# Masks and division moved to VectorE, gathered scores by DMA, a split setup, slot orders per engine, and constant matmuls ahead of TensorE's waits

### Which function is being tuned?

```python
x = x + ga * _L0_attn_ref(h, ...)          # local keys and gathered keys share one softmax
attn = jax.nn.softmax(scores.astype(jnp.float32), axis=-1).astype(v.dtype)
...
sim = jnp.where(mask, -jnp.finfo(sim.dtype).max, sim)   # windowed layers, twice
attn = jax.nn.softmax(sim, axis=-1)
...
x = x + ga * _L1_attn_ref(h, ...)
x = x + gb * _L1_ffn_ref(h, ...)
```

### What was edited?

- The mask matmuls and the identity matmuls of the gathered scores are gone. DMA writes gathered scores straight into the probability tile. VectorE adds the mask with one `tensor_tensor_reduce` for each head (sum into SBUF and row maximum), and ScalarE exponentiates in place in SBUF. The score banks are free for the next unit at `u_bias` instead of `u_exp`.
- The multiplication by the reciprocal moves from GpSimd to VectorE.
- The setup is split: the streams start behind the packed load and the modulation, and the absorbed weights and tables are computed at given slots.
- Each engine has its own order of slots.
- `keep_busy` issues matmuls of a constant bf16 tile (128x128 against 128x256), of which nothing is read, into free PSUM ahead of waits of TensorE. `BUSY` gives their numbers; the digits, in base 36, add up to 823 and 952 for the two streams, 1775 in all.

```diff
-def slot_order():
+TURNS = {
+    "pe": ("51311111234223414111111111212111311111112111211111111111222211111111211111122111111211122111111112121121121111"
...
+}
+
+
+def slot_order(engine):
...
-    for turn in TURNS:
+    for turn in TURNS[engine]:
...
                         sp.wait_ge(*at("gsc_saved", 16 * (n + 1)))
+                        if n == 0 and r > 0:
+                            sp.wait_ge(*at("y_stored", 0))
                         for t in range(GP):
                             own = score_scratch[s, n, :].rearrange("(t h g u r) -> t u g h r", t=GP, h=H, g=16, u=GP)
-                            sp.dma_start(m.gsa[p0 + t:p0 + LW:GP, T, :, :], own[t, t]).then_inc(sig(f"gsc_back{T}{s}"), 16)
+                            sp.dma_start(m.probs_a[T][p0 + t:p0 + LW:GP, :, keys(T):], own[t, t]).then_inc(sig(f"gsc_back{T}{s}"), 16)
...
-            for dst, src in loads:
-                sp.dma_start(dst, src).then_inc(sig("weights_loaded"), 16)
-            for dst, src in rows:
+            sp.dma_start(delta_row, A["raw_delta"].to_broadcast([P, DR // 2])).then_inc(sig("delta_loaded"), 16)
+            sp.dma_start(delta_col, A["delta_col"]).then_inc(sig("delta_loaded"), 16)
+            for dst, src in packed_loads:
+                sp.dma_start(dst, src).then_inc(sig("packed_loaded"), 16)
+            sp.dma_start(mem[0].x_tok, A["x"][0, :, :].rearrange("(t p) d -> p t d", p=P)).then_inc(sig("x_loaded0"), 16)
+            sp.dma_start(wmod, A["wmod"]).then_inc(sig("wmod_loaded"), 16)
+            for dst, src in absorb_loads:
+                sp.dma_start(dst, src).then_inc(sig("absorb_loaded"), 16)
+            sp.dma_start(mem[1].x_tok, A["x"][1, :, :].rearrange("(t p) d -> p t d", p=P)).then_inc(sig("x_loaded1"), 16)
+            for dst, src in table_rows:
                 n = dst.shape[-1] if len(dst.shape) == 2 else dst.shape[1] * dst.shape[2]
                 flat = dst if len(dst.shape) == 2 else dst.rearrange("p a n -> p (a n)")
-                sp.dma_start(flat, src.to_broadcast([P, n])).then_inc(sig("weights_loaded"), 16)
-            for s in range(NS):
-                sp.dma_start(mem[s].x_tok, A["x"][s, :, :].rearrange("(t p) d -> p t d", p=P)).then_inc(sig(f"x_loaded{s}"), 16)
+                sp.dma_start(flat, src.to_broadcast([P, n])).then_inc(sig("table_loaded"), 16)
+            for dst, src in table_loads:
+                sp.dma_start(dst, src).then_inc(sig("table_loaded"), 16)
             for dst, src in late_loads:
                 sp.dma_start(dst, src).then_inc(sig("late_loaded"), 16)
...
+BUSY = [("70389000008c45784400023000075521452014424b424c168500016002472010b41238c287295080309c957341210200100050c0040002"
...
+            busy = iter(BUSY[s])
...
+        still = mean_mat[:, :].bitcast(BF16)
...
+            def keep_busy(to):
+
+                for _ in range(int(next(busy), 36)):
+                    mm(to, still[:, 0:P], still, start=True, stop=True)
+
             def ln_center(n, src):
                 mm(bank[1][:, 0:L], center_mat[:, :], src, start=True, stop=True).then_inc(*one("ln_center"))
 
             def ln_var(n):
+                keep_busy(bank[2][:, 0:L])
                 pe.wait_ge(*at("ln_squared", n + 1))
                 mm(bank[2][:, 0:L], mean_mat[:, :], m.sq, start=True, stop=True).then_inc(*one("ln_var"))
...
             def att_scores(u):
 
                 T, half = u // 2, u % 2
-                n, w = keys(T), keys(T) + RANKS
+                n = keys(T)
                 if u == 0:
                     pe.wait_ge(*at("gath_evac", 12))
-                    pe.wait_ge(*at("gsa_zero", 1))
                 else:
-                    pe.wait_ge(*at("u_exp", u))
-                for j in range(2):
-                    mm(bank[j][:, 0:2 * w], ident_bf[:, :], bc(mask_a_bf[:, 160 * T:160 * T + w], 1, 2), start=True, stop=False)
+                    pe.wait_ge(*at("u_bias", u))
                 for i in range(2):
                     for j in range(2):
                         rows_ = slice(DH * j, DH * j + DH)
-                        mm(bank[j][:, w * i:w * i + n], m.qaT[rows_, 2 * half + i, cols(T)], m.kaT[rows_, key_cols(T)],
-                           start=False, stop=False)
-                pe.wait_ge(*at(f"gsc_back{T}", 64 * (1 + T)))
-                for j in range(2):
-                    last = mm(bank[j][:, 0:2 * w].rearrange("p (i n) -> p i n", i=2)[:, :, n:], ident[:, :],
-                              m.gsa[:, T, 4 * half + j:4 * half + 4:2, :], start=False, stop=True)
+                        last = mm(bank[j][:, n * i:n * i + n], m.qaT[rows_, 2 * half + i, cols(T)], m.kaT[rows_, key_cols(T)],
+                                  start=True, stop=True)
                 last.then_inc(*one("u_mm"))
 
             def turn_probs(g, u, probs, tail):
 
                 T = u // 2
-                pe.wait_ge(*at("u_prob", 4 * g + u + 1))
                 if u > 0:
                     pe.wait_ge(*at("u_pt_act", 4 * g + u))
+                keep_busy(bank[2][:, 0:L])
+                pe.wait_ge(*at("u_prob", 4 * g + u + 1))
...
-                    pe.wait_ge(*at("u_exp", 4 * l + u + 4))
-                for j in range(2):
-                    mm(bank[j][:, 0:2 * n], ident_bf[:, :], bc(mask_w_bf[:, P * T:P * T + n], 1, 2), start=True, stop=False)
+                    pe.wait_ge(*at("u_bias", 4 * l + u + 4))
                 for i in range(2):
                     for j in range(2):
                         rows_ = slice(DH * j, DH * j + DH)
                         last = mm(bank[j][:, n * i:n * i + n], m.qT[rows_, 2 * half + i, cols(T)],
-                                  m.kT[rows_, 2 * half + i, key_cols(T)], start=False, stop=(i == 1))
+                                  m.kT[rows_, 2 * half + i, key_cols(T)], start=True, stop=True)
...
+                if i == order.index((0, "N0b")):
+                    absorb()
...
-                            ins = act.activation(m.probs_a[T][:, 4 * half + h, :], bank[h % 2][:, w * (h // 2):w * (h // 2) + w],
-                                                 ACT.Exp, bias=nb[s][:, i, h:h + 1], scale=SCALE_A, accum_out=ls[s][:, i, h:h + 1])
+                            probs = m.probs_a[T][:, 4 * half + h, :]
+                            ins = act.activation(probs, probs, ACT.Exp, bias=nb[s][:, i, h:h + 1], scale=SCALE_A,
+                                                 accum_out=ls[s][:, i, h:h + 1])
...
-            def recips(g, u):
+            def normed(g, u, probs, tail):
                 dve.wait_ge(*at("u_exp", 4 * g + u + 1))
-                dve.reciprocal(rl[s][:, u, :], ls[s][:, u, :]).then_inc(*one("u_recip"))
-
-            def maxima(u, w):
-                src = ps[:, 4 * s:4 * s + 2, 0:2 * w].rearrange("p j (i n) -> p i j n", i=2)
-                st.link(dve.tensor_reduce(mx[s][:, u, :].rearrange("p (i j) -> p i j", j=2), src, AX.X, ALU.max))
+                st.link(dve.reciprocal(rl[s][:, u, :], ls[s][:, u, :]))
+                part = probs[:, :, 0:P]
+                ins = dve.tensor_tensor(part, part, bc(rl[s][:, u, :], 2, P), ALU.mult)
+                if u >= 2:
+                    ins = dve.tensor_tensor(tail.rearrange("p (h n) -> p h n", h=4), probs[:, :, P:WMAX],
+                                            bc(rl[s][:, u, :], 2, WMAX - P), ALU.mult)
+                if g == 0:
+                    part = probs[:, :, keys(u // 2):]
+                    ins = dve.tensor_tensor(part, part, bc(rl[s][:, u, :], 2, RANKS), ALU.mult)
+                ins.then_inc(*one("u_prob"))
+
+            def maxima(u, n, masked, mask, least):
+                for h in range(4):
+                    ins = dve.tensor_tensor_reduce(masked[:, h, 0:n], bank[h % 2][:, n * (h // 2):n * (h // 2) + n], mask,
+                                                   1.0, least(h), ALU.add, ALU.max, mx[s][:, u, h:h + 1])
+                st.link(ins)
...
-                        recips(0, i - 1)
+                        T, half = (i - 1) // 2, (i - 1) % 2
+                        normed(0, i - 1, m.probs_a[T][:, 4 * half:4 * half + 4, :], m.tail_a[half])
                     if i < 4:
+                        T, half = i // 2, i % 2
+                        n, probs = keys(T), m.probs_a[T][:, 4 * half:4 * half + 4, :]
+                        if i == 0:
+                            dve.wait_ge(*at("late_masked", 1))
+                        if half == 0:
+                            dve.wait_ge(*at(f"gsc_back{T}", 64 * (1 + T)))
+                        st.link(dve.tensor_reduce(mx_gathered[s][:, i, :], probs[:, :, n:], AX.X, ALU.max))
                         dve.wait_ge(*at("u_mm", i + 1))
-                        maxima(i, keys(i // 2) + RANKS)
+                        maxima(i, n, probs, mask_a_bf[:, P * T:P * T + n], lambda h: mx_gathered[s][:, i, h:h + 1])
...
+                if i == order.index((0, "F1")):
+                    absorbed()
+                if i == order.index((0, "F2")):
```

(128 more changed lines are left out.)

205 lines of the change are left out of this document (112 added, 93 removed).

### Where does the old version spend its time?

The page is one execution under the profiler, slowest core; times in us unless marked ns, Lnnn a source line. Parts: engine busy times, 40 slices in busy tenths (PEclk is TensorE's granted clock), DMA queues, the critical chain, the costliest instruction groups (busy, mean ns, idle before and its releaser), DMA issues. The chain is left out here.

```text
span 1631.8 us, 26756 instructions
## 1 busy us (share of the span) xinstructions
PE 1309.1 (80%) x10226; PEld 881.1 (54%) x10226; DVE 816.4 (50%) x2202; ACT 900.7 (55%) x2266; POOL 459.9 (28%) x596
## 2 busy tenths in 40 slices
PE   4677888779787887877988798787798888887786
PEld 4455555447565564544665555554575556454465
DVE  2453555636444537456356355455456552744633
ACT  1333557466564366744884355654676435664485
POOL 0331334212234233230034333421015423423002
PEclk9977798999797989979999799799999798898999
DMA  7102000000012100000001110000001210000000
GB/s 255 39 22 57 18 5 1 1 4 1 8 43 65 22 13 1 1 1 5 1 24 46 51 26 5 1 1 1 5 7 46 63 29 6 1 1 1 1 1 7
DMA packets 41854, 36.02 MB, mean 22 GB/s; under 512 B 31296, under 2 KB 35904, under 8 KB 40192
## 3 DMA queue, kind: packets, MB, share of 16 engines
q1 hardware_dynamic: 41728, 34.33, 7.1%
HBM read 25.30 MB, written 7.44 MB: 20 GB/s over the span
## 5 line engine op out<-in xcount | busy, mean ns | idle before, releaser
L1033 ACT ACTIVATE arena<-ps 128x512 f32<-128x512 f32 (+6 forms) x560 | 260.5, 498 | 323.1 <-PE ps L539 40.8
L1747 POOL TENSOR_TENSOR arena<-arena,small 128x512 f32<-128x512 f32 x96 | 99.8, 1039 | 241.2 <-DVE small L1365 240.8
L1778 POOL TENSOR_TENSOR arena<-arena 128x512 f32<-128x512 f32 x64 | 81.2, 1270 | 302.2 <-DVE arena L1387 302.0
L1369 DVE TENSOR_REDUCE small<-ps 128x4 f32<-128x512 f32 (+3 forms) x96 | 83.2, 867 | 158.2 <-PE ps L567 87.5
L1230 ACT ACTIVATE arena<-ps,small 128x192 f32<-128x192 f32 (+1 forms) x256 | 121.0, 492 | 40.3 <-DVE small L1555 40.3
L578 PE MATMUL ps<-packed,arena 128*128 128x128 f32 x384 | 77.7, 336 | 37.6 <-POOL arena L1747 15.0
L1603 DVE TENSOR_REDUCE small<-ps 128x4 f32<-128x1024 f32 x64 | 75.4, 1219 | 41.3 <-PE ps L918 41.0
L1504 DVE TENSOR_TENSOR gath<-ps,rank_tab 96x512 f32<-96x512 f32 x96 | 63.6, 684 | 51.0 <-PE ps L527 50.6
L708 PE MATMUL ps<-w_experts,arena 128*128 128x128 f32 x544 | 70.4, 281 | 17.1 <-DVE arena L1656 10.2
L578 PEld LDWEIGHTS ps<-packed,arena 128*128 128x128 f32 x384 | 50.6, 168 | 59.4 <-POOL arena L1747 18.8
L1656 DVE TENSOR_TENSOR arena<-arena,ps 128x512 f32<-128x512 f32 x64 | 42.2, 685 | 80.2 <-ACT arena L1321 63.3
(11 more groups left out here) (288 smaller groups left out, 3068.3 us busy)
## 6 DMA issues: line engine op xcount, KB each, us to landing
idxb<-idx_scratch SPq DMA_DIRECT2D x8, 1536.0 KB, 6.3
score_scratch<-arena SPq DMA_DIRECT2D x24, 256.0 KB
w_experts<-in_experts SPq DMA_DIRECT2D x3, 1088.0 KB, 14.8
w_wqkv<-in_wqkv SPq DMA_DIRECT2D x1, 1536.0 KB, 9.1
arena<-score_scratch SPq DMA_DIRECT2D x96, 16.0 KB, 2.0
arena<-arena SPq DMA_DIRECT2D x96, 16.0 KB, 1.8
arena<-in_x SPq DMA_DIRECT2D x8, 128.0 KB, 2.2
out_x<-arena SPq DMA_DIRECT2D x8, 128.0 KB, 1.9
```

The lines of the kernel that those rows point to most:

```text
L1033: return act.activation(dst, src, ACT.Copy)
L1369: st.link(dve.tensor_reduce(mx[s][:, u, :].rearrange("p (i j) -> p i j", j=2), src, AX.X, ALU.max))
L1747: ins = pool.tensor_tensor(part, part, bc(rl[s][:, u, :], 2, P), ALU.mult)
L1778: ins = pool.tensor_tensor(own, own, turned, ALU.add)
```

### What were the times without the change?

| what | value |
|---|---|
| time, median of 3 runs (lowest, highest) | 1629.91 us (1624.84, 1638.72) |
| profiled execution: its time, its span | 1633.54 us, 1631.8 us |
| TensorE matmul busy | 1309.1 us, 80% of the span, 10226 instructions |
| VectorE busy | 816.4 us, 50% |
| ScalarE busy | 900.7 us, 55% |
| GpSimd busy | 459.9 us, 28% |
| mean granted TensorE clock of the core | 0.9 of full speed |

### Faster or slower?

The edit saved 5.0% of the run time.

The changed kernel took 1553.8 us, median of 4 runs (1548.75 to 1555.12), beside 1634.32 us for the kernel before. The ratio is 0.9504 with a 95% interval of 0.9443 to 0.9565: some 80 us, or 5%, faster. The profiled execution has a span of 1547.0 us and a mean granted clock of 0.967, where before it was 1631.8 us and 0.900.

A forecast was written before the change was run, and what follows sets the result against it. TensorE was taken to bound the long middle. Matmuls -50, fillers +30, clock -65, banks and chain -10, setup -15 and VectorE +10 summed to -100 us, so 1530 us, range 1465 to 1605.

The forecast's parts named there:

- The split setup: Setup: ScalarE and GpSimd do nothing from 30 to 40 us; starting the streams behind the first loads saves about 15 us.
- The matmuls taken off TensorE: TensorE's work: removing mask matmuls (52 us) and gathered-score matmuls (29 us) saves 50 of these 81 us.
- banks that come free earlier and the chain without GpSimd: Softmax chain: banks freed one step earlier and one engine less in the chain save 10 us.
- VectorE's load: VectorE: masked maxima and division add some 120 us to its 751, leaving it under TensorE; 10 us of delay charged.
- The fillers and the clock: Long middle: a higher clock saves 65 of up to 130 us; 1775 fillers mostly fall into waits, costing 30 us.
- the thin stretch from 895 to 900 us: Sign in the middle: TensorE busy 1.88 of 5 us, the next 5 us wholly at clock 0.50.
- the total of 100 us: Whole kernel: all savings less all charges, 100 us off, giving 1530 us.
- The other side: Fillers miss waits at half clock, VectorE releases most waits: about 1660 us; slower by over 1% had chance 0.07.

### Why the time came out where it did

**The main cause.** A list of slots for each engine in place of one common list is worth 45 us of the 80. With the one list of the kernel before on all engines and no fillers the kernel took 1612.08 us, with a list for each engine and no fillers 1566.86 us, all else equal. In this kernel every engine takes its instructions in the order of its list, so with one common list for two streams an engine that has nothing to do for the next slot waits even where the other stream's slot is ready for it. With their own lists TensorE's wait for the normed keys of GpSimd fell from 53.7 us (32 waits) to 8.2 us (11 waits), and its idle time from 362.2 to 328.2 us at nearly the same clock. TensorE's new list does not give this by itself: with all five engines on it and no fillers the wait for the keys is as short as 13.4 us, but TensorE waits 26.5 us for the rotated queries and 13.7 us for a table of the gathering, against 2.7 and 2.5 us with a list for each, and the kernel took 1622.58 us. So this list pays when the other engines have lists of their own. Whether another common list could come near it is not shown.

**The split setup** was put at 15 us. With both orders and fillers undone the first projection started at 28.57 us, in the changed kernel at 25.64 us, before at 48.91 us: 20 to 23 us. In the kernel with both undone this head start stays to the end: the same projection of the last round starts at 1233.2 us there and at 1254.8 us before, 21.6 us earlier. The term was right in its mechanism and a little small.

**The matmuls taken off TensorE** were put at 50 us of their 81, with 10 more for banks that come free earlier and the chain without GpSimd, less 10 for VectorE's load. This step failed. With masks, gathered scores, division and setup changed and neither orders nor fillers, the kernel took 1612.08 against 1638.6 us, 26.5 us less (20 to 39 by the interval of the ratio), of which the setup is 20.3 (48.91 to 28.57 us). About 6 us are left by the medians, and 1.6 by the profiled spans, where 50 were forecast. TensorE's busy time did fall, from 1309.1 to 1247.7 us, but its idle time rose from 322.7 to 362.2 us. The forecast took 50 of the 81 us because TensorE is idle a fifth of the time, and a busy share of 80% does not say that. In place of it the runs show a chain through several engines. TensorE's waits for free score banks did fall, from 26.9 to 14.7 us, but its waits for ScalarE's copies out of PSUM in attention rose from 18.2 to 60.9 us and those for the keys from 42.8 to 53.7 us. A masked maximum on VectorE is now four operations of 285 to 415 ns on average and four accumulator reads of 82 ns for each unit, instead of one reduction of 867 ns, in front of every exponential, and ScalarE's waits for VectorE ahead of the exponentials rose from 86.0 to 98.6 us. That this longer step is what makes ScalarE's copies late, and so ate the removed matmuls, is argued from the rows; no run had the masks alone, or the gathered scores alone, put back. For the division there is a run, under the one common list and with fillers: with it back on GpSimd the kernel took 1615.14 instead of 1618.5 us, no difference.

**The fillers and the clock** were put at 35 us net, 65 won by the clock and 30 paid in delays. This term was too large as well. The price of a filler was near (0.14 us forecast, 275.1/1773 = 0.155 us measured), and the clock did rise, on one chip from 0.903 without them to 0.962. The time fell there by 7.8 us, and with the one common list it did not fall (1618.5 us with fillers, 1612.08 without). TensorE's real work, counted over all matmuls but the fillers, took 1159.4 us with them and 1235.6 us without, 76.2 us less. But the time in which TensorE was idle or had only fillers rose from 1566.7 - 1235.6 = 331.1 us to 1557.6 - 1159.4 = 398.2 us, and of the 76.2 us the profiled span kept 9.1. The real work still had to wait for other engines: the wait of the gathered attention's scores for VectorE was 23.1 us without fillers and 23.1 us with them. How much of the loss is such waiting, and how much is fillers that stood in front of work that was ready, no run tells apart.

The Trainium skill, page "TensorE: Matmul & The Clock Gate", section "Terms", prices throttled time at that time times (1 - K/N), where K/N is the granted share. A mean clock of 0.903 over 1566.7 us and of 0.962 over 1557.6 us would be about 304 and 118 us at half speed, so by its rule, as an estimate, 93 us less. TensorE's real work fell by 76.2 us, not far from that, and the kernel's time by 7.8 us: here the penalty is one on TensorE's own time and not on the path to the end.

That activity holds the clock up is shown by the fillers themselves: nothing but matmuls without use was added, and the mean granted clock rose from 0.903 to 0.962. A single fall can be followed in windows of the kernel before:

```profile
885.00:890.00 5.00, 3.67 (x18) 2.00 (x17) 4.00 (x20) 0.00 (x0) 4.12 (x7) 0.97 0.19 49
890.00:895.00 5.00, 4.31 (x55) 3.34 (x54) 2.06 (x14) 2.74 (x7) 0.00 (x0) 0.69 0.10 18
...
905.00:910.00 5.00, 4.80 (x27) 2.91 (x26) 1.16 (x2) 1.14 (x4) 1.40 (x2) 0.50 0.57 211
910.00:915.00 5.00, 3.38 (x15) 1.82 (x14) 0.46 (x3) 2.31 (x9) 2.21 (x4) 0.50 0.02 3
915.00:920.00 5.00, 5.00 (x30) 4.41 (x29) 3.10 (x6) 2.59 (x10) 0.21 (x1) 0.50 0.00 0
920.00:925.00 5.00, 3.71 (x45) 1.94 (x44) 1.78 (x4) 2.61 (x6) 3.09 (x4) 0.95 0.09 15
```

Half speed (1.2 GHz) held wholly from 900 to 920 us, and behind the fully busy stretch from 915 to 920 us the clock was back at 0.95. The forecast laid the fall to the thin stretch from 895 to 900 us, where TensorE was busy 1.88 of 5 us; the rows show that it had begun before, at a clock of 0.69 from 890 to 895 us. The same page, section "What's actually happening", says that the throttled state is the default and activity releases it; by that, the trace agrees.

**The orders** had no term in the forecast, and they were the largest part, 45 us. None of the rows that it drew on speaks of them, but the trace of the kernel before has one that does: TensorE's largest wait, 42.8 us in 26 times, was for a 1.04 us operation of GpSimd on the keys. So it is luck in good part that the total of 100 us came near the measured 80: about 85 us of terms that gave 14 (6 for the removed matmuls and what goes with them, 8 for the fillers), 15 that gave 20, and 45 from where nothing was forecast. The parts, 26.5 + 45.2 + 7.8 = 79.5 us, make up the whole when they are added in this order; they are not independent, as the fillers gave nothing under the one common list, and the orders are worth some 62 us where both kernels have fillers (ratios 0.9885 and 0.9504).

**The other side**, that fillers miss the waits and run at half clock, to 1660 us, did not come: in the changed kernel nine in ten of them took under 300 ns, with a median of 273, where the shortest took 269 and the longest 422, so most ran at full clock. Under the common list, which they weren't counted for, the kernel with them was 6 us slower at the medians, with intervals of the two ratios that overlap.

### What carries over to other kernels?

Where two independent streams share in-order engines under one common list, try a list for each engine before taking work off the busiest one; look in the waits for a short operation on a lightly loaded engine that the busy engine waits for nearly every time. A busy share of 80% does not say that removed work counts: compare how much idle time comes in its place. And a higher granted clock of TensorE shortens the end only where TensorE's real work is the chain; price it by a run without the fillers.

### What was not expected of the hardware?

The mean granted clock rose by 0.06 and the busy time of TensorE's real work shrank by 76 us, 6%, with hardly a trace in the time: 1564.06 to 1556.24 us. Matmul records overlap, so the rows of single lines add up to more than the engine's busy time, and taking one row off the total says too little of what is left. A `tensor_tensor_reduce` comes with a separate accumulator read of 82 ns on VectorE for each, 31.6 us in all here. And VectorE multiplied 128x512 in SBUF in 692 ns where GpSimd took 1039 ns, which was no gain for the kernel under the one common list, the only one where it was tried.
